# Last gate and up tiles packed into one and a half, and t turned by a transposing transfer

## The edit

The last tile of gate (96 wide) takes in 32 columns of up, and the last tile of up keeps 64. The dense products of these 64 are made two at a time, two blocks of H each into its own half of the partitions of one bank; ScalarE copies the upper half and VectorE adds it. The LoRA B products of up for this tile are 64 and 32 wide, into two banks. t is turned by a transposing transfer on SyncE's queue for all chunks but the first. The row scale of the FFN (`h_scale` of row 0) moves behind the last pair on VectorE. The host lays the weights out to match.

```diff
+        w_gu = [sb(f"w_gu_{h}", [P, 2 * KH * F], F16) for h in ("hi", "lo")]
+        LAST_W = (P, 2 * FL - P)
+        UPPER = LAST_W[1]
+        assert UPPER == P // 2
+        wg = [w[:, 0:KH * (F - FL + LAST_W[0])] for w in w_gu]
+        wu = [w[:, KH * (F - FL + LAST_W[0]):] for w in w_gu]
...
+        def gu_width(rnd, n):
+
+            mat, t, cnt = PIECES[n]
+            if rnd == 0 and t == KF - 1:
+                return LAST_W["gu".index(mat)]
...
+        def gu_tile(c, h, m):
+
+            M = P if m < KF - 1 else LAST_W[c]
+            return [(wg, wu)[c][h][:, tile_at(c, m) + k * M:tile_at(c, m) + (k + 1) * M] for k in range(KH)]
...
+            def turn_t(i):
+                held((s_texp, TILES * (i + 1)))
+                sp.dma_start_transpose(tst_gu[:, :, :, :, :].rearrange("p s c j n -> p (s c) (j n)"),
+                                       texp_gu[:, :, :, :, :].rearrange("p s c m l -> p (s c m l)")).then_inc(s_tst, 16)
...
             spread_b_gu(LO_LANES, b_lo)
+            turn_t(1)
             sp.wait_ge(s_ad_lo, 1)
...
                         turn_qh(s)
+                turn_t(i + 1)
+                if kept is None:
                     store_y(i - 1, 0)
...
+            def last_dense(bank, c, first=False):
+
+
+                to = banks[bank][c][:, 0:CH]
+                if first:
+                    pe.wait_ge(s_free, piece_for("gu"[c], KF - 1))
+                w_hi, w_lo = [gu_tile(c, h, KF - 1) for h in range(2)]
+                if c == 0:
+                    for k in range(KH):
+                        split_products(to, w_hi[k], w_lo[k], x_hi[:, k, :], x_lo[:, k, :], k == 0, False)
+                    return
+                for k in range(KH // 2):
+                    for n, (w, xs) in enumerate(((w_hi, x_hi), (w_hi, x_lo), (w_lo, x_hi))):
+                        for j in range(2):
+                            at = k + j * KH // 2
+                            pe.matmul(to[j * UPPER:(j + 1) * UPPER], w[at], xs[:, at, :], start=(k == 0 and n == 0),
+                                      stop=(j == 1 and k == KH // 2 - 1 and n == 2))
+
+            def last_lora(bank, c):
+
+                gate, up = banks[bank]
+                for g in range(GRP):
+                    own = slice(g * TG, (g + 1) * TG)
+                    t = tst_gu[:, g // 2, c, g % 2, :]
+                    at = b_col(c, KF - 1)
+                    if c == 0:
+                        mm = pe.matmul(gate[0:FL, own], b_gu[0:LR, g, at:at + FL], t, start=False, stop=(g == GRP - 1))
+                    else:
+                        pe.matmul(up[0:UPPER, own], b_gu[0:LR, g, at:at + UPPER], t, start=False, stop=(g == GRP - 1))
+                        mm = pe.matmul(gate[FL:P, own], b_gu[0:LR, g, at + UPPER:at + FL], t,
+                                       start=False, stop=(g == GRP - 1))
+                return mm
...
             def lora_pair(p, bank):
                 for m in tiles(p):
                     for c in range(G2):
-                        mm = lora_tile(m, c, bank, m in (2 * p + 1, KF - 1))
+                        if m == KF - 1:
+                            mm = last_lora(bank, c)
+                        else:
+                            mm = lora_tile(m, c, bank, m == 2 * p + 1)
                 mm.then_inc(s_gu, 1)
 
             def gate_up_pair(p, bank):
                 for m in tiles(p):
                     for c in range(G2):
+                        if m == KF - 1:
+                            last_dense(bank, c)
+                            mm = last_lora(bank, c)
+                            continue
                         dense_tile(m, c, bank, True)
                         mm = lora_tile(m, c, bank, True)
...
-                    dense_half(1, 1, 0)
-                    turn_t_gu(i + 1)
-                    dense_half(1, 1, 1)
+                    dense_pair(1, 1)
...
                 down(i, 1)
-                if not last:
-                    turn_t_gu(i + 1)
...
+                if p == PAIRS - 1:
+                    nc.scalar.copy(gact[0:UPPER, p % 2, 1], banks[bank][1][UPPER:P, 0:CH])
...
-                v.scalar_tensor_tensor(out=a, in0=banks[bank][1][0:M, 0:n * CH], scalar=gate_unscale * ACT_SCALE,
-                                       in1=a, op0=ALU.mult, op1=ALU.mult).then_inc(s_act, 1)
+                if n == 2:
+                    parts = [(a, banks[bank][1][0:M, 0:n * CH])]
+                else:
+                    half = gact[0:UPPER, p % 2, 1]
+                    v.tensor_tensor(half, banks[bank][1][0:UPPER, 0:CH], half, ALU.add).then_inc(s_usum, 1)
+                    dve.wait_ge(s_usum, i + 1)
+                    parts = [(a[UPPER:FL], banks[bank][0][FL:P, 0:CH]), (a[0:UPPER], half)]
+                for gate, up in parts:
+                    made = v.scalar_tensor_tensor(out=gate, in0=up, scalar=gate_unscale * ACT_SCALE,
+                                                  in1=gate, op0=ALU.mult, op1=ALU.mult)
+                made.then_inc(s_act, 1)
                 dve.wait_ge(s_act, k)
                 v.tensor_copy(act_hi[0:M, 2 * p:2 * p + n].rearrange("p a n -> p (a n)"), a).then_inc(s_ahi, 1)
...
+                        if n == PAIRS - 1:
+                            h_scale(TILES * done, FSTEPS * done + NBLK, hbuf[:, 0], 0)
...
-                        if n == NBLK - 1:
-                            h_scale(TILES * done, FSTEPS * done + NBLK, hbuf[:, 0], 0)
...
-                tst_gu_copy(i + 1)
...
-        "wgT": by_tiles("L0_cond_W_gate"), "wuT": by_tiles("L0_cond_W_up"), "wdT": flip("L0_cond_W_down"),
+        "wgT": by_tiles(np.concatenate([gate, up[:, last_up:]], axis=1)), "wuT": by_tiles(up[:, :last_up]),
+        "wdT": flip("L0_cond_W_down"),
```

More of the change, by code:

```diff
@@ L86, in sem @@
             return ctx.enter_context(nc.semaphore(name))
-        wg = [sb(f"wg_{h}", [P, KH * F], F16) for h in ("hi", "lo")]
-        wu = [sb(f"wu_{h}", [P, KH * F], F16) for h in ("hi", "lo")]
+        w_gu = [sb(f"w_gu_{h}", [P, 2 * KH * F], F16) for h in ("hi", "lo")]
[4 more added lines that the diff above has]
+        wu = [w[:, KH * (F - FL + LAST_W[0]):] for w in w_gu]
         wd_both = sb("wd_both", [P, 2, KF, H], F16)
@@ L155, in adaln_ffn @@
         kept_h, kept_qh_rows, kept_qhT, kept_xres = [], [], [], []
-        for n, (wide, rest, turned_rows) in enumerate(((wg[0], wg[1], b_hi), (wu[0], wu[1], b_lo))):
-            kept_h.append(wide[:, :].bitcast(F32).rearrange("p (s f) -> p s f", s=TILES))
+        for n, turned_rows in enumerate((b_hi, b_lo)):
+            wide, rest = [w[:, n * KH * F:(n + 1) * KH * F] for w in w_gu]
+            kept_h.append(wide.bitcast(F32).rearrange("p (s f) -> p s f", s=TILES))
             kept_qh_rows.append(rest[:, 0:QH].bitcast(BF16).rearrange("p (s f) -> p s f", s=TILES))
@@ L254, in adaln_ffn @@
         s_qh_tail = [sem(f"tail_qh{n}_made") for n in range(TAIL_N)]
+        s_usum = sem("up_halves_added")
         s_act = sem("act_made")
@@ L273, in adaln_ffn @@
         s_tdhi = sem("t_d_hi_made")
-        s_tst = sem("tst_gu_made")
+        s_tst_first = sem("first_tst_gu_made")
+        s_tst = sem("tst_gu_turned_in")
         s_tstd = sem("tst_d_made")
@@ L290, in adaln_ffn @@
         assert KF % 2 == 1
-        def gu_width(t, cnt):
+        def gu_width(rnd, n):
+            mat, t, cnt = PIECES[n]
+            if rnd == 0 and t == KF - 1:
+                return LAST_W["gu".index(mat)]
             return min(F, (t + cnt) * P) - t * P
@@ L336, in piece_view, with piece_dram @@
                 return mem[0:P if cnt == 2 else FL, 0:cnt * H]
-            return mem[:, 0:KH * gu_width(t, cnt)]
-        def piece_dram(gT, uT, dT, n):
+            return mem[:, 0:KH * gu_width(rnd, n)]
+        def piece_dram(rnd, gT, uT, dT, n):
             mat, t, cnt = PIECES[n]
@@ L345, in piece_dram, with tile_at @@
             src = gT if mat == "g" else uT
-            return src[:, t * P * KH:t * P * KH + KH * gu_width(t, cnt)]
-        def tile_at(t):
-            return 0 if t == KF - 1 else KH * FL + t * P * KH
+            return src[:, t * P * KH:t * P * KH + KH * gu_width(rnd, n)]
+        def tile_at(c, t):
+            return 0 if t == KF - 1 else KH * LAST_W[c] + t * P * KH
         def split_dest(h, n):
@@ L355, in split_dest @@
                 return wd[h][0:P if cnt == 2 else FL, t:t + cnt, :].rearrange("p k n -> p (k n)")
[L356 to L363, removed]
+            c = "gu".index(mat)
+            return (wg, wu)[c][h][:, tile_at(c, t):tile_at(c, t) + KH * gu_width(0, n)]
+        def gu_tile(c, h, m):
+            M = P if m < KF - 1 else LAST_W[c]
+            return [(wg, wu)[c][h][:, tile_at(c, m) + k * M:tile_at(c, m) + (k + 1) * M] for k in range(KH)]
         def piece_tiles(rnd, n):
@@ L370, in piece_tiles @@
                 return w, w3d[0:w.shape[0], t:t + cnt, :].rearrange("p k n -> p (k n)")
-            width = gu_width(t, cnt)
+            width = gu_width(rnd, n)
```

(45 more changed lines are left out.)

## What the kernel has to compute

```python
# N = 128*32 = 4096 rows, H = 512, F = 1376; 16 experts of rank 16, one for each of 128 samples
def lora_add(base, inp, A, B):
    t = einsum('bri,bni->bnr', A[0][idx], inp)
    return base + einsum('bor,bnr->bno', B[0][idx], t) * 0.5
gate = lora_add(x @ W_gate.T, x, A_gate, B_gate)
up   = lora_add(x @ W_up.T,   x, A_up,   B_up)
act  = silu(gate) * up
y    = lora_add(act @ W_down.T, act, A_down, B_down)
# an FFN with quantized rows and ternary weights
g = bitlinear(y, w_gate); u = bitlinear(y, w_up)
out = x + bitlinear(square(relu(g)) * u, w_down)
```

## The kernel as it stood

| | |
|---|---|
| median of 3 runs | 1043.49 us (1043.02 to 1043.78) |
| profiled execution, its own time | 1040.66 us |
| span of its profile | 1038.8 us |
| TensorE matmul busy | 1019.9 us (98%) |
| VectorE busy | 607.8 us (59%) |
| ScalarE busy | 367.2 us (35%) |
| GpSimd busy | 143.6 us (14%) |
| mean granted TensorE clock | 0.996 |

### Profiler output for the unedited kernel

One profiled execution on the slowest core, in us unless ns is written; L12 is line 12 of the kernel. 1 busy time (PEld: TensorE's weight loads), 2 busy tenths in 40 slices (PEclk: granted clock), 3 DMA queues, 4 the chain that ended last, 5 costly groups with the idle time before them and its releaser, 6 DMA issues.

```text
span 1038.8 us, 25491 instructions
## 1 busy us (share of the span) xinstructions
PE 1019.9 (98%) x9899; PEld 710.8 (68%) x9899; DVE 607.8 (59%) x1356; ACT 367.2 (35%) x486; POOL 143.6 (14%) x104
## 2 busy tenths in 40 slices
PE   9799999999999999999999999999999999999997
PEld 7567776758677585766858667586775857668443
DVE  6664557672836638375483745738366383753486
ACT  5517454522415133241431514224151332412274
POOL 1412010201101011110101102011010111101050
PEclk9999999999999999999999999999999999999999
DMA  9979769455434444543346334454444445430333
GB/s 311 326 261 288 200 191 259 121 139 156 131 105 146 107 128 129 140 145 95 105 129 166 127 87 123 137 152 129 109 148 108 120 129 146 147 89 22 77 73 102
DMA packets 139405, 150.81 MB, mean 145 GB/s; under 512 B 72641, under 2 KB 112322, under 8 KB 137442
## 3 DMA queue, kind: packets, MB, share of 16 engines
q1 hardware_dynamic: 126482, 126.27, 44.5%
q10 hardware_dynamic: 12880, 23.96, 7.3%
HBM read 86.31 MB, written 8.39 MB: 91 GB/s over the span
## 4 chain that ended last, share of the span: by engine, by line
PE 87%; DVE 4%; SPq 4%; DMA 2%; issue 1%; ACT 1%; POOL 0%; ACTq 0%; DVEq 0%
PE ps_o L636 10%; PE ps_o L637 10%; PE ps_o L638 10%; PE ps_u L874 6%; PE ps_g L636 5%; PE ps_u L636 5%; PE ps_u L637 5%; PE ps_u L638 5%; PE ps_g L637 5%; PE ps_g L638 5%; PE ps_g L719 4%; PE ps_u L721 4%; PE ps_g L857 2%; SPq L461 1%; PE ps_o L719 1%
## 5 line engine op out<-in xcount | busy, mean ns | idle before, releaser
L1634 POOL TENSOR_TENSOR act_area<-gact,act_area 128x512 f16<-128x512 f32 x96 | 124.2, 1294 | 834.6 <-DVE act_area L1352 834.6
L1349 DVE SCALAR_TENSOR_TENSOR gact<-ps_u,gact 128x512 f32<-128x512 f32 x64 | 43.8, 685 | 182.8 <-ACT gact L1057 182.8
L636 PE MATMUL ps_g<-x_hi,wg_hi 128*128 128x256 f16 x504 | 137.7, 273 | 0.5 <-DVE gact L1349 0.5
L636 PE MATMUL ps_u<-x_hi,wu_hi 128*128 128x256 f16 x504 | 138.0, 274 | 0.0
L636 PE MATMUL ps_o<-wd_both,act_area 128*128 128x512 f16 (+1 forms) x352 | 134.2, 381 | 3.9 <-DVE wd_both L1245 3.0
L637 PE MATMUL ps_u<-x_lo,wu_hi 128*128 128x256 f16 x504 | 137.9, 274 | 0.0
L638 PE MATMUL ps_u<-x_hi,wu_lo 128*128 128x256 f16 x504 | 137.8, 273 | 0.0
L638 PE MATMUL ps_g<-x_hi,wg_lo 128*128 128x256 f16 x504 | 137.7, 273 | 0.0
L637 PE MATMUL ps_g<-x_lo,wg_hi 128*128 128x256 f16 x504 | 137.7, 273 | 0.0
L637 PE MATMUL ps_o<-wd_both,act_area 128*128 128x512 f16 (+1 forms) x352 | 134.0, 381 | 0.0
L638 PE MATMUL ps_o<-wd_both,act_area 128*128 128x512 f16 (+1 forms) x352 | 133.9, 380 | 0.0
(11 more groups left out here) (243 smaller groups left out, 2113.7 us busy)
## 6 DMA issues: line engine op xcount, KB each, us to landing
b_raw<-in_b_all SPq DMA_DIRECT2D x120, 204.0 KB, 3.9
b_gu<-b_hi SPq DMA_DIRECT2D x30, 688.0 KB, 5.7
qhT_area<-in_a_d_all SPq DMA_DIRECT2D x128, 88.0 KB, 2.0
b_gu<-b_lo SPq DMA_DIRECT2D x15, 688.0 KB, 8.0
x_stage<-in_xc SPq DMA_DIRECT2D x15, 512.0 KB, 3.6
xres<-in_x SPq DMA_DIRECT2D x28, 256.0 KB, 2.8
out<-xres SPq DMA_DIRECT2D x28, 256.0 KB, 2.4
x_stage<-in_a_gu_all SPq DMA_DIRECT2D x104, 64.0 KB, 2.7
```

Source lines behind the costliest of these rows:

```text
L636: pe.matmul(psum_out, l_hi, r_hi, start=first, stop=False)
L1349: v.scalar_tensor_tensor(out=a, in0=banks[bank][1][0:M, 0:n * CH], scalar=gate_unscale * ACT_SCALE, in1=a, op0=ALU.mult, op1=ALU.mult).the ...
L1634: nc.gpsimd.tensor_tensor(act_lo[0:M, 2 * p:2 * p + n].rearrange("p a n -> p (a n)"), gact[0:M, p % 2, 0:n].rearrange("p a n -> p (a n)"), ...
```

## Measured

Run time stayed within half a per cent, up by 0.47%.

| | before | after |
|---|---|---|
| median | 1043.51 us (6 runs) | 1047.63 us (6 runs) |
| profiled execution, its own time | 1040.66 us | 1046.63 us |
| span of its profile | 1038.8 us | 1044.8 us |

The ratio is 1.0047, with a 95% interval of 1.0034 to 1.0061: the change made the kernel slower by about 4 to 5 us. The profiled execution of before happened to be a quick one, so the two traces are 6.0 us apart where the medians are 4.1.

What follows compares the result with a forecast made beforehand. TensorE was taken to bound the kernel, busy 98% of the span; 7.2 us from the pairs and 3.2 us from the turning sum to 10.4 us, less 1 us for the first three chunks: 1034.0 us, range 1029.0 to 1039.0.

Steps and rivals of the forecast that it cites:

- Dense products of up in pairs, 0.65 us saved per chunk: Last up tile: 64-wide products sharing the array in pairs save 0.65 us of 1.31 us per chunk.
- 0.2 us per chunk for going into and out of narrow tiles: Last pair on TensorE: the two switches cost an estimated 0.2 us per chunk, leaving 16 x 0.45 = 7.2 us.
- The eight narrow LoRA B products take about what the four wide ones did.: LoRA B of up, last tile: eight narrow products take about 0.11 us, like the four wide ones.
- The turning of t leaves TensorE, 0.21 us in each of 15 chunks.: After the down products: four turning products leave TensorE, saving 15 x 0.21 = 3.2 us; some 0.1 us switch stays.
- The transfer is hidden in the steady chunks.: Transfer for t: needs some 2.5 us, can start before 415.3 us, next LoRA B product at 422.3, so hidden.
- 1 us for the first three chunks.: First three chunks: 1 us taken off for the last pair's longer chain and the second chunk's transfer queueing behind B.
- The strongest way to the slower side: Transfer for t late behind others on its queue, TensorE waiting about 1.2 us 15 times: 1051 us; slower given 0.06.

Runs made afterwards that it cites:

- the packing alone: Kernel before with only the packed last tiles, t still turned by TensorE: 1058.87 us with the row scale moved behind the last pair, 1051.80 us with it in its old place.

## Afterwards

### Why the prediction was wrong

**Main cause.** The forecast was 1034.0 us, faster by about 10; the kernel took 1047.6 us where it had taken 1043.5, slower by about 4. The eight LoRA B products of up for the last tile run in turns with 64-wide and 32-wide stationary tiles, and after each change of width TensorE starts the next product only 0.13 to 0.15 us after the one before: 1.11 us per chunk for what four full-width products did in 0.12. Over 16 chunks that is 16 x 0.99 = 15.8 us, more than all that the change saves (16 x 0.64 + 15 x 0.23 = 13.7). With the same eight products grouped by width (four and four) they took 0.44 us and the kernel 1038.5 us; with all of them 32 wide, still in turns between the two PSUM banks, twelve products took 0.32 us and the kernel 1037.8 us. Either way the kernel is faster than before (1042.4 us beside them, ratios 0.9961 and 0.9951). So it is neither the number of narrow products nor the turns between banks. The Trainium skill states in "TensorEngine Tiling (Array Packing)", section "Key Properties", that changing the tiling mode, and not just the tile, drains TensorE. The traces agree in that each change between 64 and 32 holds the next product back to 0.13 to 0.15 us, where products of one width follow after about 0.03.

Point by point:

- *Dense products of up in pairs, 0.65 us saved per chunk.* Right: 0.67 us instead of 1.31, so 0.64 saved. It was read from LoRA A's narrow products, which are all of one width, and for the dense pairs, also of one width, that carried over.
- *0.2 us per chunk for going into and out of narrow tiles.* About right for these two: 0.15 us for going in (0.26 from gate's LoRA B to the first narrow product, where it was 0.11) and about 0.12 for going out (0.14 from the last narrow product to the next wide one, where a narrow one alone takes 0.03). That is 0.27 us, 1.1 us too little over 16 chunks. What the forecast did not count are the seven changes inside, between the eight narrow LoRA B products. Their price was at hand: the trace of before shows about 0.1 us at each change, around LoRA A and ahead of down's LoRA product.
- *"The eight narrow LoRA B products take about what the four wide ones did."* Wrong, and this decided it. This is the step that failed: the term was put at no extra cost at all. The products took 1.11 us, 0.99 without the way out, against 0.12 for the four wide ones. The 0.87 us more make 13.9 us over 16 chunks, out of 15.4 between the forecast gain of 9.4 us and the 6.0 us that the traces show as lost.
- *The turning of t leaves TensorE, 0.21 us in each of 15 chunks.* Right: 0.31 us from down's last product to the next where it was 0.54, so 0.23. With the turning moved alone, a steady chunk took 62.76 us instead of 63.00 and the kernel 1041.1 us (ratio 0.9987, interval up to 1.0000).
- *The transfer is hidden in the steady chunks.* Right: no wait for it in the steady chunks, and 0.6 us in two early ones. It is worth more than its 0.23 us here. The same change moved the FFN's row scale behind the last pair on VectorE, which makes the rows of t late; with TensorE turning them, it waited 0.63 us per chunk and the packing alone took 1058.9 us. With the scale in its old place the packing alone took 1051.8. The forecast counted nothing for this move; in the full change the transfer covers its effect.
- *1 us for the first three chunks.* About right: the third and fourth chunk together took 113.78 us instead of 111.93, which is 1.3 us more than two steady chunks' +0.27 each. TensorE waited 3.9 us there for GpSimd's half of the activations where it had waited 0.9, while a wait of 1.6 us ahead of the turning is gone. With the narrow products grouped these two chunks still took 113.67 us, with 4.1 us of the same wait in them, though each steady chunk was 0.67 us shorter; so part of what is saved on TensorE early on is waited away again.
- *The strongest way to the slower side was a late transfer, at 1051 us.* The sign came out so, but not for that reason.

The sum with the measured terms: -16 x 0.64 + 16 x 0.99 + 16 x 0.15 - 15 x 0.23 + 1.3 = +5.9 us, and the traces are 6.0 us apart (the medians 4.1).

### What to carry to other kernels

Narrow tiles side by side gain what the widths promise as long as the neighbours in time have the same width; in the order of products, count the changes of width, and price each from the trace (here 0.10 to 0.12 us beyond the product's own 0.03, as much as a 256-column product at its distance of 0.109 from the next). Small products are the place to look: with 64 columns (0.03 us each) a change costs several times the product, so group them by width or cut the wider ones down to the narrower width. And when a change has several parts, time each alone: here the transfer covered a delay that another part made, and in the sum neither shows.

### What the runs showed of the hardware

- Changes of the stationary tile's width hold back the start of the next product: alternating 64 and 32 wide, eight products of 64 columns took 1.11 us; four and four, 0.44 us; twelve 32-wide ones in turns between two PSUM banks, 0.32 us with the changes around them.
- Going from 128 wide to 96 showed no such delay: the first 96-wide product started 0.11 us behind a 128-wide dense one. Going from 96 to 64 came with one: four 96-wide products of 64 columns took 0.26 us to the next (64-wide) product, where four 128-wide ones between 128-wide neighbours took 0.11.
- Two 64-wide products of 256 columns on separate halves of the array follow one another as one full product does, 0.11 us a pair.
